# Turned scores in pairs in the last two attention steps, gates and sums of the first pair inside them, and the feed-forward's second factor on ScalarE and GpSimd

## What was changed

The turned tiles of steps 14 and 15 are issued two at a time (`turned_pair`), over four PSUM banks instead of three; the four-bank ring begins once all row maxima are taken. The products, gates and sums of the first pair of token tiles lie inside step 15. The second product of each hidden tile is copied out of PSUM by ScalarE and multiplied by GpSimd. The PSUM banks, the order of the products and the filler products (`keep_warm`, 36 before and 14 after between the steps and the feed-forward's end) change with it.

```diff
-        OUT_BANKS = ((0, 1, 7), (2, 3, 4), (0, 1, 6), (0, 1, 7))
+        OUT_BANKS = ((0, 1, 7), (2, 3, 4), (5, 0, 1), (2, 3, 4))
+        OUT_T = (0, 1, 0, 1, 5, 0, 1, 7)
+        H_BANKS = ((5, 0), (1, 7))
+        XT2 = (7, 2)
...
-            return 3 + (16 * step + 4 * kt + pos) % 3
+            tile = 16 * step + 4 * kt + pos
+            return 3 + tile % 3 if tile < FREE_ST else 2 + (tile - FREE_ST) % 4
...
+            def second_factor(b, f):
+
+                n = FT * b + f
+                gp.wait_ge(sm["h_v"], n + 1)
+                gp.wait_ge(sm["h_side"], n + 1)
+                gp.tensor_tensor(u_sb[:, f, b, :], hv[:, n % 2], h3s[:, n % 2], ALU.mult).then_inc(sm["u_ready"], 1)
...
-                act.activation(th[:, n % 2], bank(2 + 2 * (n % 2)), ACT.Tanh, scale=0.5).then_inc(sm["h_tanh"], 1)
+                act.activation(th[:, n % 2], bank(H_BANKS[n % 2][0]), ACT.Tanh, scale=0.5).then_inc(sm["h_tanh"], 1)
+                act.wait_ge(sm["h_mm"], 2 * n + 2)
+                if n >= 2:
+                    act.wait_ge(sm["u_ready"], n - 1)
+                act.activation(h3s[:, n % 2], bank(H_BANKS[n % 2][1]), ACT.Copy).then_inc(sm["h_side"], 1)
...
-            for n in range(STEPS):
+            for n in range(STEPS - 2):
                 step_max(n)
+            o_take(0)
+            o_take(1)
+            o_inv(STEPS - 2)
+            o_norm(STEPS - 2, (STEPS - 1) % 2, (STEPS - 1) // 2)
+            o_take(2)
+            o_take(3)
+            gate_logits(0)
+            x1_pair(0)
+            o_inv(STEPS - 1)
+            o_norm(STEPS - 1, STEPS % 2, STEPS // 2)
+            early_stats2(0)
...
-                dve.wait_ge(sm["h_v"], n + 1)
-                dve.wait_ge(sm["h_mm"], 2 * n + 2)
-                dve.tensor_tensor(u_sb[:, f, b, :], hv[:, n % 2], bank(3 + 2 * (n % 2)), ALU.mult).then_inc(sm["u_ready"], 1)
...
-            gate_logits(0)
-            x1_pair(0)
-            gate_logits(1)
             o_inv(STEPS)
             o_norm(STEPS, 1, B * NG)
-            early_stats2(0)
+            gate_logits(1)
             x1_pair(1)
             stats2(0)
+            gate_logits(2)
             xh2(0)
-            gate_logits(2)
             x1_pair(2)
+            gate_logits(3)
             early_stats2(1)
             ffn(0, 0)
+            x1_pair(3)
+            stats2(1)
             ffn(0, 1)
-            gate_logits(3)
-            x1_pair(3)
             ffn(0, 2)
-            stats2(1)
+            xh2(1)
             ffn(0, 3)
-            xh2(1)
+            ffn(1, 0)
             x2(0)
-            ffn(1, 0)
             ffn(1, 1)
             xh3(0)
...
+                if tile == FREE_ST:
+                    pe.wait_ge(sm["s_max"], 16 * STEPS)
                 if tile >= 3:
-                    pe.wait_ge(sm["st_free"], tile - 2)
+                    pe.wait_ge(sm["st_free"], tile - (2 if tile <= FREE_ST else 3))
...
+            def turned_pair(n, kt, j):
+
+                t = (n, kt + 1) if kt < QT - 1 else (n + 1, 0)
+                if t[0] == STEPS:
+                    return
+                if kt == QT - 1:
+                    pe.wait_ge(m_done[t[0] % 4][j // 2], 32 * (t[0] // 4 + 1))
+                score_t(*t, HEADS[j])
+                score_t(*t, HEADS[j + 1])
+                for f in range(2):
+                    score_t_diag(*t, HEADS[j], f)
+                    score_t_diag(*t, HEADS[j + 1], f)
...
+            def last_steps():
+
+                n = STEPS - 2
+                for kt in range(QT):
+                    turned_pair(n, kt, 0)
+                    weighted_behind(n, kt)
+                    turned_pair(n, kt, 2)
+                    if kt == 0:
+                        max_t(n + 1)
+                    if kt == 2:
+                        o_back(n)
+                    out_t(kt)
+                n = STEPS - 1
+                for kt in range(QT):
+                    turned_pair(n, kt, 0)
+                    if kt == 1:
+                        out_product(1)
+                        turned_pair(n, kt, 2)
+                    weighted_behind(n, kt)
+                    if kt != 1:
+                        turned_pair(n, kt, 2)
+                    if kt == 0:
+                        out_product(0)
+                pe.wait_ge(sm["x1_step"], 2)
+                o_back(n)
+                weighted(n, QT - 1)
...
+            out_product(2)
+            pe.wait_ge(sm["o_norm"], STEPS)
             pe.wait_ge(sm["o_evac"], STEPS + 1)
             for q in range(QT):
                 ins = pe.transpose(bank(7)[:, P * q:P * (q + 1)], oev[:, P * q:P * (q + 1)], ident)
             ins.then_inc(sm["ot_ready"], 1)
+            out_product(3)
             for t in range(QT, NT):
                 out_t(t)
-            pe.wait_ge(sm["oT_sb"], NT)
-            keep_warm(5, 8)
+            keep_warm(6, 8)
+            pe.wait_ge(sm["wc_in"], 16)
             out_product(4)
             out_product(5)
-            keep_warm(5, 4)
+            out_product(6)
+            out_product(7)
             xT2(0)
-            keep_warm(7, 8)
+            keep_warm(6, 6)
+            pe.wait_ge(sm["x1_step"], 24)
             h_products(0, 0)
             h_products(0, 1)
-            out_product(6)
-            out_product(7)
             h_products(0, 2)
             ffn_out(0, 0)
+            xT2(1)
             h_products(0, 3)
             ffn_out(0, 1)
+            h_products(1, 0)
             ffn_out(0, 2)
-            keep_warm(7, 8)
             ffn_out(0, 3)
-            xT2(1)
-            keep_warm(7, 8)
-            h_products(1, 0)
             h_products(1, 1)
             h_products(1, 2)
+            ffn_out(1, 0)
             h_products(1, 3)
-            for f in range(FT):
-                ffn_out(1, f)
+            ffn_out(1, 1)
+            ffn_out(1, 2)
+            ffn_out(1, 3)
             xT3(0)
```

More of the change, by code:

```diff
@@ L38 @@
 A_BUFS = 3
-T_AT = (5, 7, 9, 11)
-O_AT = (10, 11)
+PAIRED = STEPS - 2
+FREE_ST = 16 * PAIRED + 4
 BULK = 112
@@ L146, in program @@
         q_sb = kvf[:, 6144:7168].rearrange("p (t d) -> p t d", t=NT)
+        h3s = kvf[:, 6144:7168].rearrange("p (n s) -> p n s", n=2)
         v_sb = kvf[:, 7168:8192].rearrange("p (t d) -> p t d", t=NT)
@@ L204, in program @@
           woT woT_sb fold_mm fold_sb oT oT_sb p_mm logits gate_exp x1_step
-          var2 rstd2 xh2_ready xT2 nx2 h_mm h_tanh h_v u_ready y_mm x2_done
+          var2 rstd2 xh2_ready xT2 nx2 h_mm h_tanh h_side h_v u_ready y_mm x2_done
           var3 rstd3 xh3_ready xT3 nx3 qv_mm k_mm q_max q_exp k_max k_exp kt_mm kt_sb ctx_mm ctx_sb qT qT_sb
@@ L478, in _, with outer_terms @@
             link(gp.tensor_tensor(cgb, cond, rw[:, R_OB:R_OB + P].unsqueeze(1).broadcast_to([P, B, D]), ALU.mult))
[L479 to L482, removed]
+            def second_factor(b, f):
[3 more added lines that the diff above has]
+                gp.tensor_tensor(u_sb[:, f, b, :], hv[:, n % 2], h3s[:, n % 2], ALU.mult).then_inc(sm["u_ready"], 1)
+            def outer_terms(b):
                 t = slice(QT * b, QT * (b + 1))
@@ L487, in _ @@
                     .then_inc(sm["gb_ready"], 1)
+            inv_std(1, 1e-6, 0, QT, (sm["var2"], 1), sm["rstd2"])
+            second_factor(0, 0)
+            inv_std(1, 1e-6, QT, NT, (sm["var2"], 2), sm["rstd2"])
+            second_factor(0, 1)
+            second_factor(0, 2)
+            second_factor(0, 3)
+            second_factor(1, 0)
+            inv_std(2, 1e-5, 0, QT, (sm["var3"], 1), sm["rstd3"])
+            second_factor(1, 1)
+            second_factor(1, 2)
+            second_factor(1, 3)
+            outer_terms(0)
+            inv_std(2, 1e-5, QT, NT, (sm["var3"], 2), sm["rstd3"])
+            outer_terms(1)
             for b in range(B):
@@ L578, in step @@
                         act.activation(ls[:, :], ls[:, :], ACT.Exp).then_inc(sm["loc_exp"], 1)
-                    if n == STEPS - 1 and kt == 3:
+                    if n == STEPS - 1 and kt == 2:
                         gate_exp(0)
@@ L595, in nx2 @@
                 act.wait_ge(sm["xT2"], b + 1)
-                act.activation(nT[:, b, :], bank((5, 0)[b]), ACT.Identity, scale=ga[:, 1, b:b + 1],
+                act.activation(nT[:, b, :], bank(XT2[b]), ACT.Identity, scale=ga[:, 1, b:b + 1],
                                bias=ba[:, 1, b:b + 1]).then_inc(sm["nx2"], 1)
@@ L644, in o_copy @@
                 act.wait_ge(sm["oT"], t + 1)
-                act.activation(oT_sb[:, t % QT], bank(5 + t % 2 * 2).rearrange("p (i c) -> p i c", i=4), ACT.Copy) \
+                act.activation(oT_sb[:, t % QT], bank(OUT_T[t]).rearrange("p (i c) -> p i c", i=4), ACT.Copy) \
                     .then_inc(sm["oT_sb"], 1)
+            o_copy(4)
             gate_exp(1)
[L650 to L653, removed]
+            for t in range(QT + 1, NT):
+                o_copy(t)
+            gate_exp(2)
             nx2(0)
-            gate_exp(2)
             h_tanh(0, 0)
```

(72 more changed lines are left out.)

## What the kernel has to compute

```python
o1 = _mha(nx, grid_wq, grid_wk, grid_wv, grid_wo, gb)   # all keys, distance bias
o2 = _mha(nx, reg_wq, ...)                              # neighbours only
o3 = _mha(nx, ent_wq, ...)                              # neighbours only
o4 = _mha(nx, sem_wq, sem_wk, sem_wv, sem_wo, sb)       # all keys, no bias
gate = softmax(concatenate([o1, o2, o3, o4], -1) @ fus_wg + fus_bg, -1)
fused = (gate[..., 0:1] * o1 + ... + gate[..., 3:4] * o4) @ fus_wo
x = x + g_m[:, None, :] * fused
nx2 = _ln(x, ln2_g, ln2_b) * (1 + sc_f[:, None, :]) + sh_f[:, None, :]
ffn = silu(nx2 @ ffn_w1) * (nx2 @ ffn_w3) @ ffn_w2
x = x + g_f[:, None, :] * ffn
# then a linear-attention layer on x, which the change leaves alone
```

## Baseline

| | |
|---|---|
| time, median of 3 runs | 294.19 us (292.85 to 295.4) |
| the profiled execution's own time | 292.6 us |
| its span | 290.7 us |
| TensorE (PE) busy | 269.4 us, 93% |
| VectorE (DVE) busy | 235.6 us, 81% |
| ScalarE (ACT) busy | 191.7 us, 66% |
| GpSimd (POOL) busy | 95.3 us, 33% |
| chain that ended last | PE 55%, DVE 30%, ACT 5% |

### Its profile

How to read it: one execution, slowest core, us unless ns; L and a number is a source line. 1 busy time by engine, 2 the same in 40 slices (tenths; PEclk the granted TensorE clock), 3 DMA queues, 4 the chain that set the end, 5 groups by cost and what they waited for, 6 DMA issues and landing times.

```text
span 290.7 us, 5987 instructions
## 1 busy us (share of the span) xinstructions
PE 269.4 (93%) x2220; PEld 133.2 (46%) x2221; DVE 235.6 (81%) x527; ACT 191.7 (66%) x375; POOL 95.3 (33%) x148
## 2 busy tenths in 40 slices
PE   8879998989999999999998999999999799998984
PEld 4446754533333333433332333423425666666863
DVE  3776798689999999999999999999212969887683
ACT  2576434868889878988887988888794321124522
POOL 5134111009679112123632763446300010304130
PEclk9999999799999999999999999999999999999999
DMA  7996983822202201110210110200000000000002
GB/s 242 236 291 196 367 240 92 250 100 57 56 2 59 58 13 47 55 37 22 58 55 3 58 39 21 56 2 4 2 0 2 0 0 3 0 1 2 0 0 76
DMA packets 17945, 20.38 MB, mean 70 GB/s; under 512 B 1942, under 2 KB 16858, under 8 KB 17502
## 3 DMA queue, kind: packets, MB, share of 16 engines
q1 hardware_dynamic: 17916, 19.99, 23.1%
HBM read 10.88 MB, written 6.82 MB: 61 GB/s over the span
## 4 chain that ended last, share of the span: by engine, by line
PE 55%; DVE 30%; ACT 5%; SPq 4%; issue 3%; DMA 2%; POOL 0%; DVEq 0%; ACTq 0%
DVE mneg L749 20%; PE ps L1179 14%; PE ps L1134 11%; PE ps L1085 6%; PE ps L1156 3%; SPq L284 3%; PE ps L1328 2%; DVE x_sb L854 2%; PE ps L1092 2%; PE ps L1034 2%; DMA stk<-mrow 2%; PE ps L1068 2%; PE ps L1339 2%; PE ps L1191 2%; PE ps L1269 1%
## 5 line engine op out<-in xcount | busy, mean ns | idle before, releaser
L749 DVE TENSOR_REDUCE mneg<-ps 128x1 f32<-128x512 f32 x256 | 159.4, 679 | 14.0 <-PE ps L1144 11.8
L570 ACT ACTIVATE parts<-ps 128x512 f32<-128x512 f32 x256 | 134.0, 591 | 25.5 <-PE ps L1156 12.1
L1156 PE MATMUL ps<-stk 63*128 63x512 bf16 x256 | 84.0, 388 | 1.7 <-ACT parts L570 0.7
L1134 PE MATMUL ps<-stk 60*128 60x512 bf16 x256 | 80.5, 387 | 4.7 <-DVE mneg L749 2.7
L1179 PE MATMUL ps<-parts,vb 128*32 128x512 f32 x512 | 68.0, 604 | 0.2 <-ACT oev L561 0.2
L1134 PEld LDWEIGHTS ps<-stk 60*128 60x128 bf16 x256 | 20.0, 93 | 70.3 <-DVE mneg L749 49.1
L363 POOL CAST mprt<-mneg 128x16 bf16<-128x16 f32 x16 | 3.4, 211 | 96.7 <-DVE mneg L749 71.5
L1166 PE MATMUL ps<-cb 64*128 64x64 bf16 (+1 forms) x256 | 29.4, 198 | 0.0
L1144 PE MATMUL ps<-cb 64*128 64x64 bf16 (+1 forms) x256 | 28.5, 198 | 0.0
L1156 PEld LDWEIGHTS ps<-stk 63*128 63x128 bf16 x256 | 21.2, 93 | 13.0 <-ACT parts L570 7.5
L1144 PEld LDWEIGHTS ps<-cb 64*128 64x128 bf16 x256 | 21.2, 97 | 10.9 <-issue 0.7
(11 more groups left out here) (162 smaller groups left out, 367.4 us busy)
## 6 DMA issues: line engine op xcount, KB each, us to landing
kv<-kv SPq DMA_DIRECT2D x2, 896.0 KB
stk<-qk_gk SPq DMA_DIRECT2D x16, 96.0 KB, 2.3
stk<-qk_gq SPq DMA_DIRECT2D x16, 96.0 KB, 2.3
stk<-qk_sk SPq DMA_DIRECT2D x16, 96.0 KB, 2.2
stk<-qk_sq SPq DMA_DIRECT2D x16, 96.0 KB, 2.2
stk<-mrow SPq DMA_DIRECT2D x64, 3.0 KB
wc<-pk_c SPq DMA_DIRECT2D x1, 1024.0 KB, 6.0
qk_gk<-parts SPq DMA_DIRECT2D x2, 384.0 KB, 3.9
```

The source lines that it names most:

```text
L570: act.activation(a_buf[:, (4 * n + kt) % A_BUFS, h, :], bank(st_bank(n, kt, pos)), ACT.Exp) \
L749: dve.tensor_reduce(mneg[:, step % 2, r:r + 1], bank(s_bank(step, r)), AX.X, ALU.max, negate=True) \
L1134: ins = pe.matmul(dst, stk[at:at + MROW, u, 1, pair, P * q:P * (q + 1)], stk[at:at + MROW, u, 0, pair, :], start=True, stop=u % 2 == 1)
L1156: ins = pe.matmul(bank(st_bank(step, kt, pos)), stk[at:at + MROW + PARTS, u, 0, pair, P * kt:P * (kt + 1)], stk[at:at + MROW + PARTS, u, 1 ...
```

## Measured

Change in run time: +1.0%.

| | before | after |
|---|---|---|
| median, 20 runs each | 294.65 us | 298.85 us |
| lowest to highest | 292.85 to 297.36 | 295.18 to 301.2 |
| ratio, 95% interval | | 1.0105 [1.0078, 1.0132] |
| span of the profiled execution | 290.7 us | 293.8 us |
| TensorE busy | 269.4 us | 266.5 us |

The kernel became slower by 1.05%, about 3.1 us.

A forecast was written before the change was run, and what follows sets the result against it. TensorE and ScalarE bound steps 14 and 15, then a VectorE chain, then TensorE's products. The last feed-forward sum ends near 261.2 instead of 262.80, the 28 us behind it stay: 1.6 us less, 292.5 us, range 290.2 to 294.6.

The forecast's parts named there:

- Pairing in steps 14 and 15: Steps 14 and 15: fewer splits save TensorE some 3 us, ScalarE passes perhaps 2; last weighted sum near 223.2, not 225.05.
- The first hidden product starts no sooner: Feed-forward start: VectorE's work from 225.8 on, including the third pair's sums, puts it at about 236.3, as before.
- One hole of about 2 us: Feed-forward: TensorE waits about 2 us for batch 1's normalised tiles ahead of hidden product (0, 3).
- GpSimd takes it at 1.26, under TensorE's 2.8 per round; only the last shows.: Feed-forward, eight rounds: a 0.69 us multiplication moves from VectorE to GpSimd at 1.26 us, hidden except in the last.
- The clock: TensorE's clock in the feed-forward: the prediction has no term for it to fall behind the hole.
- The way to the other side: Strongest adverse case: ScalarE's chain swallows the pairing, the hole ahead of (0, 3) grows to 4 us; 295.5 us, no own chance.

## Afterwards

### Why the prediction was wrong

It forecast 292.5 us with a range of 290.2 to 294.6, 1.6 us less than before; the kernel became 1.05% slower, about 3.1 us, and its median over all runs was 298.85.

The main cause of the outcome: GpSimd's new multiplications (1.26 us each) hold up certain VectorE operations whose tensors lie in SBUF. The four normalisations ahead of batch 1's turned tiles took 3.02 us instead of 1.11; TensorE, whose next item in the fixed order was these tiles, stood idle meanwhile; and its granted clock fell from 1.00 to 0.50, so that hidden product (0, 3) behind, batch 0's last, took 3.56 us instead of 1.88. Two runs separate the parts. With one wait added, so that GpSimd doesn't multiply during these normalisations, and filler products holding the clock up, the feed-forward took 26.22 us in the profiled execution; with the fillers alone 28.13; with neither 29.92. So the collision cost 1.91 us and the clock 1.79. The feed-forward before took 26.45. In whole-kernel ratios to before: 0.9992, 1.0064 and 1.0105; neighbouring intervals overlap, so the sizes rest on the traces, and the ratios agree in direction and roughly in size. With the multiplication put back on VectorE, and with it ScalarE's copies gone, the kernel took 293.34 us, ratio 0.9981.

Point by point:

- **Pairing in steps 14 and 15, worth about 1.9 us net (last weighted sum at 223.2).** Right: 223.40, 1.65 us sooner than before. The wait of the first pair for the last row maximum was forecast at about 1 us and measured at 1.10.
- **The first hidden product starts no sooner (236.3), since it now waits for the third pair's sums.** Right: 236.17 against 236.35. The gain of the steps ends in that wait, 1.68 us on TensorE. The whole of the outcome was then the feed-forward's, forecast at 24.9 us and measured at 29.92.
- **"One hole of about 2 us" ahead of hidden product (0, 3).** Here the sum was mis-sized, and this is the step that failed. TensorE stood 3.77 and 0.68 us, 2.45 more than forecast, and the hidden product started at 248.17, where the forecast's terms give about 244.8. The normalisations were 1.91 us longer than alone and the gate's last multiplication 0.73, together 2.64, about the miss. That the 0.73 passed on to TensorE in full is argued, not shown.
- **"GpSimd takes it at 1.26, under TensorE's 2.8 per round; only the last shows."** The length was right, 1.26 to 1.27 us, but it took GpSimd to work beside VectorE at no cost, and that is why the hole came out too small. With GpSimd made to wait for one normalisation, nothing else changed, that normalisation fell to 1.11 us and another that still met a multiplication stayed at 2.06. What shows at the end was larger too: the last three sums took 4.08 us, against 2.84 with the multiplication on VectorE, so 1.24 us where the forecast's sum leaves about 0.7.
- **The clock.** The forecast put it at nothing, although it named the hole and the change took out 22 of 36 fillers. The hidden product behind the hole took 1.68 us too long, and fillers in the hole gave back 1.78 us of the feed-forward with the collision untouched. Twelve more fillers ahead of the first hidden product brought no further gain (ratios 1.0055 and 1.0064): where they stand counted for more than how many there are.
- **The way to the other side: ScalarE swallows the pairing, a hole of 4 us, 295.5 us.** The size of the hole was about right, 4.45 us, but the pairing wasn't swallowed, and neither the hole's cause nor the clock behind it was named.

The page "SBUF — State Buffer" of the Trainium skill, section "Who interferes with whom", states what would have changed the forecast: VectorE and GpSimd share a pair of SBUF ports as an exclusive lock, which a VectorE operation with two SBUF inputs needs against a GpSimd operation that reads SBUF, and which `tensor_scalar` can take in its two-port modes, and whoever comes second waits for the whole instruction. The trace agrees: the gate's `TENSOR_TENSOR` with both inputs in SBUF ended just behind a GpSimd multiplication, each of the two held `TENSOR_SCALAR` steps took as long as one, and a `SCALAR_TENSOR_TENSOR` with one input in PSUM that ran wholly within GpSimd's multiplications, in the kernel with the one wait added, kept its 0.69 us.

Left open: why single executions still differ by some 4 us with the clock held up, of which some 2 us arise ahead of step 14; where the clock fell in the changed kernel's slower executions, down to a mean of 0.970 against 0.986 in the profiled one, which is among the fastest; and what hoisting the first hidden product from under the third pair's sums would give, which wasn't tried. The forecast's 1.6 us of gain were not reached by any of the kernels: the best ratio is 0.9981, with an interval that holds 1.

### What to carry to other kernels

Before work moves from VectorE to GpSimd, list which VectorE operations run beside it with all their tensors in SBUF; here multiplications with two SBUF inputs and normalisations by `tensor_scalar` stood still for up to the length of the GpSimd instruction, while statistics and a reciprocal did not. The price is read at whatever waits for them, here four short normalisations on TensorE's path. In a fixed order, an item that waits for a chain of small operations belongs behind independent products: issuing such a product, hidden product (0, 3), first brought the ratio from 1.0105 to 0.9994 with the collision still there. A hole in TensorE's work is priced with what its clock does behind it, here 1.8 us on top of 4.45 us of standing.

### What the runs showed of the hardware that was not expected

- A VectorE multiplication of 8 elements per partition, both inputs in SBUF, took 0.90 us instead of 0.17 while GpSimd multiplied 512 elements per partition. In the same 1.26 us a reciprocal of the same tile, which reads one tensor, took 0.17 us as ever. Four statistics steps (`BATCH_NORM_STATS2`, 128x128, one SBUF input) within another GpSimd multiplication of 1.27 us took 0.87 us, as they do alone.
- Four normalisation steps beside two GpSimd multiplications (2.49 us from 244.76) took 3.02 us: the first took 1.28 and the second 1.30, one for each multiplication, and the last two ran freely at 0.34.
- The length of TensorE's idle time alone didn't settle the clock behind it. In the profiled executions the next hidden product took 1.89 us after 2.84 us, 3.23 after 3.51, and 3.56 after 3.77. But the same idle time of 1.68 us ahead of the first hidden products left them at 5.42 us in the changed kernel and was followed by a clock of 0.58 and 7.11 us in the one with the swapped order.
